# Attention with top-2 experts: each part of q and k stored once for all its copies, and the k load moved ahead of the last heads

### What does this kernel compute?

```python
# x: 16 x 512 x 128, H = 16 heads, D = 8, L = 64, 8 experts of width 256, top 2
Q = (x @ Wq.T).reshape(b, t, h, d)
latent_k, latent_v = x @ Wk_down.T, x @ Wv_down.T
q_lat = einsum('bthd,hdl->bthl', Q, q_to_latent)
logits = einsum('bthl,bsl->bhts', q_lat, latent_k) / sqrt(l)     # causal mask
attn = softmax(logits)
heads = einsum('bhtl,hld->bthd', einsum('bhts,bsl->bhtl', attn, latent_v), v_up)
x = layernorm(x + heads.reshape(b, t, h * d) @ Wout.T)
top_logits, sel = top_k(x @ w_gate, 2)
y = sum over the two chosen experts of softmax(top_logits) * ((silu(x @ w1) * (x @ w3)) @ w2)
x = layernorm(x + y)
```

### What was edited?

Each part is stored as soon as it is made, by one transfer that writes all its copies (the source is broadcast), so that a batch has three stores for q and three for k in place of six and six. The order of the parts in the stacks is changed so that the copies of a part stand at a constant pitch, and the order of the rows of the projections so that partition and row of memory run together. In SyncE's order the store of the third head group comes first, then the part stores with the loads of both stacks, and then the store of the fourth head group with what follows it. POOL makes the last part of k in slot (1, 0) and not in (1, 2).

```diff
-BLOCKS = ((0, 0, 0, 1, 1, 2), (0, 1, 2, 0, 1, 0))
+BLOCKS = ((2, 1, 0, 0, 0, 1), (0, 0, 0, 2, 1, 1))
...
-            def store_parts(b, w):
-
-                sp.wait_ge(s_parts, 2 * b.num + w + 1)
-                for place, p in enumerate(BLOCKS[w]):
-                    sp.dma_start(parts_dram[w][b.buf][place].rearrange("d h t -> h d t"), qk_parts[w][:, p, :])\
-                      .then_inc(s_pst[w][b.buf], 16)
+            def store_part(b, w, p):
+
+                sp.wait_ge((s_hi, s_mid, s_parts)[p], 2 * b.num + w + 1)
+                places = [n for n, part in enumerate(BLOCKS[w]) if part == p]
+                pitch = places[1] - places[0] if len(places) > 1 else 1
+                dst = parts_dram[w][b.buf][places[0]:places[-1] + 1:pitch].rearrange("n d h t -> (d h) n t")
+                src = qk_parts[w][:, p:p + 1, :].to_broadcast([P, len(places), T])
+                sp.dma_start(dst, src).then_inc(s_pst[w][b.buf], 16)
...
-                sp.wait_ge(s_pst[w][b.buf], len(BLOCKS[w]) * 16 * (b.round + 1))
+                sp.wait_ge(s_pst[w][b.buf], PARTS * 16 * (b.round + 1))
...
-                if far.exists:
-                    store_parts(far, 0)
-                    if not prev.exists:
-                        store_parts(far, 1)
                 if prev.exists:
                     store_heads(prev, 2)
+                if far.exists:
+                    for w, p in ((0, 0), (0, 1), (1, 0), (0, 2), (1, 1)):
+                        store_part(far, w, p)
+                    load_stack(far, 0)
+                    store_part(far, 1, 2)
+                    load_stack(far, 1)
+                if prev.exists:
                     store_heads(prev, 3)
-                if far.exists:
-                    load_stack(far, 0)
-                if prev.exists:
                     sp.wait_ge(s_hd[prev.buf], QUAD * 16 * (prev.round + 1))
...
-                if far.exists:
-                    if prev.exists:
-                        store_parts(far, 1)
-                    load_stack(far, 1)
...
-                        if (g, v) in ((0, 4), (1, 2)) and far.exists:
+                        if (g, v) in ((0, 4), (1, 0)) and far.exists:
                             last_part(g)
...
-                            wait(act, s_pst[w][before.buf], len(BLOCKS[w]) * 16 * (before.round + 1))
+                            wait(act, s_pst[w][before.buf], PARTS * 16 * (before.round + 1))
...
             def in_order(ap):
-                return ap.rearrange("p (e g d) -> p e g d", e=2, d=D)
+                return ap.rearrange("p (d e g) -> p e g d", e=2, d=D)
```

### Where does the old version spend its time?

One profiled execution on the slowest core, in us unless ns is written; L12 is line 12 of the kernel. 1 busy time (PEld: TensorE's weight loads), 2 busy tenths in 40 slices (PEclk: granted clock), 3 DMA queues, 4 the chain that ended last, 5 costly groups with the idle time before them and its releaser, 6 DMA issues. The chain is left out here.

```text
span 1191.4 us, 23945 instructions
## 1 busy us (share of the span) xinstructions
PE 873.2 (73%) x7455; PEld 447.5 (38%) x7456; DVE 714.8 (60%) x1753; ACT 597.4 (50%) x1355; POOL 541.2 (45%) x706
## 2 busy tenths in 40 slices
PE   3466867888778679687786887988239999999800
PEld 1223333434334334343343343322216666666500
DVE  2565657668668667685685766822245555555455
ACT  1115646646556456474564564654015555555537
POOL 3103324454554545544544445355335555555651
PEclk9958889879889899898897898876559999999955
DMA  3435268264363462643634526121112222222295
GB/s 94 87 77 116 69 156 210 74 157 122 84 174 90 119 142 84 147 119 81 172 92 118 136 68 155 36 72 56 49 55 77 73 73 74 72 73 71 60 258 165
DMA packets 122395, 125.33 MB, mean 105 GB/s; under 512 B 23979, under 2 KB 102317, under 8 KB 119232
## 3 DMA queue, kind: packets, MB, share of 16 engines
q1 hardware_dynamic: 113856, 107.22, 36.1%
q0 software_dynamic: 8448, 16.93, 4.6%
HBM read 59.13 MB, written 64.69 MB: 104 GB/s over the span
## 5 line engine op out<-in xcount | busy, mean ns | idle before, releaser
L710 ACT ACTIVATE probs<-score 128x512 f32<-128x512 f32 x640 | 364.4, 599 | 330.3 <-PE score L524 327.7
L848 DVE TENSOR_REDUCE part_max<-maxs 128x8 f32<-128x1024 f32 x320 | 386.0, 1217 | 229.0 <-PE maxs L576 227.9
L454 POOL TENSOR_SCALAR_AFFINE_SELECT probs<-probs 128x512 f32<-128x512 f32 (+1 forms) x320 | 175.0, 547 | 400.7 <-ACT probs L710 397.8
L549 PE MATMUL maxs<-k_stack,q_stack 48*128 48x512 bf16 (+3 forms) x1024 | 233.5, 335 | 130.1 <-DMA k_stack<-parts_k 117.2
L524 PE MATMUL score<-q_stack,k_stack 51*128 51x512 bf16 (+3 forms) x1024 | 265.1, 332 | 17.8 <-ACT probs L710 10.1
L601 PE MATMUL attn<-probs,v_aug 128*32 128x512 f32 (+3 forms) x2048 | 219.0, 504 | 1.8 <-POOL probs L454 1.8
L1099 POOL DMA_INDIRECT expert_results<-res,res_to x136 | 133.7, 983 | 120.9 <-DVE res_to L1228 101.5
L549 PEld LDWEIGHTS maxs<-k_stack,q_stack 48*128 48x128 bf16 x1024 | 73.5, 99 | 295.7 <-DMA k_stack<-parts_k 121.6
L574 PE MATMUL maxs<-ahead,rows_of 64*128 64x256 bf16 (+1 forms) x640 | 164.1, 276 | 0.0
L472 POOL DMA_INDIRECT expert_rows<-image,row_i x128 | 127.9, 999 | 41.8 <-issue 28.2
L1135 PE MATMUL psH<-w,rowsT 128*128 x272 | 141.3, 601 | 4.9 <-ACT rowsT L1179 4.6
(11 more groups left out here) (153 smaller groups left out, 1021.0 us busy)
## 6 DMA issues: line engine op xcount, KB each, us to landing
heads<-heads_out SPq DMA_DIRECT2D x64, 256.0 KB, 2.6
parts_q<-q_parts SPq DMA_DIRECT2D x96, 128.0 KB, 2.4
parts_k<-k_parts SPq DMA_DIRECT2D x96, 128.0 KB
q_stack<-parts_q SPq DMA_DIRECT2D x32, 384.0 KB, 5.9
k_stack<-parts_k SPq DMA_DIRECT2D x32, 384.0 KB, 6.4
rows<-expert_rows SPq DMA_DIRECT2D x136, 65.0 KB
ya<-expert_results SPq DMA_DIRECT2D x32, 256.0 KB, 5.4
x<-_attn_hidden_states_dram SPq DMA_DIRECT2D x16, 256.0 KB, 3.0
```

Of the source, the lines that this page charges most:

```text
L454: pool.affine_select(out=blocks, in_=blocks, compare_op=ALU.is_ge, fill=0.0, base=0, pattern=pattern, channel_multiplier=-1).then_inc(s_tr ...
L549: pe.matmul(bank[:, c0:c0 + P * (i + 1)], qs[lo:lo + MAX_ROW, HP * g + pr, P * i:P * i + P], ks[lo:lo + MAX_ROW, HP * g + pr, 0:P * (i + 1 ...
L710: act.activation(probs[:, g % 2, k, :], score[:, k % 2], ACT.Exp).then_inc(s_exp, 1)
L848: dve.tensor_reduce(part_max[:, kind, :, at:at + 4], maxs[:, (g * MB + m) % 2].rearrange("p c (i t) -> p c i t", t=P), AX.X, ALU.max)\
```

### How fast was the old version?

| | |
|---|---|
| median of the runs (lowest to highest) | 1195.66 us (1188.19 to 2581.01) |
| the profiled execution: its own time, span | 1193.19 us, 1191.4 us |
| PE busy | 873.2 us, 73% |
| DVE busy | 714.8 us, 60% |
| ACT busy | 597.4 us, 50% |
| POOL busy | 541.2 us, 45% |

### What did the forecast say?

PE's 6.7 us wait per batch for the k stack was the bound; late denominators, through DVE, would limit the gain to 1.9 us for 13 batches, 25 us, plus some 5 us: 1195.7 - 30, about 1166 us, range 1118 to 1196.

### Did it help?

The changed kernel takes 1200.58 us (median of 14 runs, 1196.73 to 1209.04) against 1192.81 us before. The prediction was 1166 us, with a range of 1118 to 1196. The profiled execution took 1207.15 us, with a span of 1205.0 us: it is 6.6 us longer than the median, where the one before lies at its median.

A forecast was written before the change was run, and what follows sets the result against it.

The forecast's parts named there:

- The k load: SyncE's queue: k load, at most 6.5 us, lands near 438.9, just before PE asks at 439; PE's 6.7 us wait almost vanishes.
- The head store: SyncE's queue: the last head store is issued after the k load, near 433, and lands behind it near 440.
- who waits for that store: After the last head store: only the denominators wait for it, and through them DVE, then PE until near 444.
- The denominators' chain: DVE: denominators come near 442, wanted at 437.63; after a 1.2 us reduction PE may write maxima near 444, not 446.
- The prediction's 2.1 us: Denominators: they need 2.1 us more after the last head store lands near 440, and come near 442.
- a gain of 1.9 us: Per batch: PE resumes near 444, not 446, saving 1.9 us for 13 batches, 25 us.
- The first batches: Start of the kernel: no heads are in the way there, a gain of some 5 us.

### Why was the prediction wrong?

**The k load was placed rightly.** The prediction held that the k stack, whose lateness stopped PE for 6.7 us per batch (87.5 us in 13 waits), would arrive just in time, since the parts are stored when made. It put the start of the k load 23 us into the batch. In the changed kernel the load starts 23.0 us into the batch and not 30.4, and from 120 us on PE doesn't wait for it at all; a single wait of 3.0 us stands between 100 and 120 us.

**The head store was placed rightly too.** The prediction let the fourth head store land some 31 us into the batch, behind the k load. In the batch read it is issued at 437.69, right after the k load's two transfers, and has landed by 444.50, 30.7 us in: at most 6.8 us, where the head stores before had a median of 2.6 us. The Trainium skill, DMA: Bandwidth & Descriptors, under Queues, rings and completion order, says that on each DMA engine descriptors are consumed in ring order. By that rule the store's descriptors wait for those of the loads ahead of it, and the trace agrees, with 6.8 us against 2.6.

**The step that failed is who waits for that store.** The prediction named one consumer, the denominators, and through them DVE. It left out ACT and so put its wait at nothing. Before ACT copies the first head group of a batch into its buffer, it waits until a counter shows all four head stores of the batch before; the slot that it writes was stored more than 30 us earlier, but the counter doesn't tell the stores apart. In the kernel before, the fourth store has landed by 430.39, when SyncE issues the denominator load, and ACT makes the copy without a wait at 432.91 (start, duration, line, transfer or instruction):

```profile
430.39 0.58 SPq L361 DMA_DIRECT2D denom<-heads  x1
432.91 0.60 ACT L738 ACTIVATE heads_out<-attn 128x512 f32<-128x512 f32 x1
```

So ACT comes to this copy 24.2 us into the batch (432.91 - 408.70), and the store was 2.5 us ahead of it. With the store landing at 31 us, a wait of 6 to 7 us could have been read from the trace before. The changed kernel showed 6.18 us in the batch read.

**The main cause, shown.** The changed kernel exchanges PE's wait for the k stack for ACT's wait on the head store: 80.7 us in 13 waits, 6.2 us each, with PE's waits on ACT up from 9.2 to 91.2 us. With the fourth head store issued ahead of the k load and nothing else altered, ACT's wait was 3.5 us and the kernel took 1125.22 us, 75 us less than the changed kernel's 1200.58 us and 5.5% less than the kernel before. With no transfer moved, but ACT's first copy waiting only for the three other stores, it took 1152.15 us, 48 us less. The first of these runs moves the store and the second only the wait, so the two together leave the wait on the shared counter as the cause.

**The denominators' chain was real, and mis-ranked.** The prediction let them land 33 us into the batch and hold DVE. They do land there: their load is issued 30.7 us into the batch and lands in 2.0 to 2.2 us. The prediction's 2.1 us was the least of a row with a median of 5.6 us, taken without a reason, and it came out right. But DVE doesn't wait, because it has already stopped behind PE, and PE behind ACT. Only with ACT's wait on the shared counter taken away do the denominators show: DVE waits 47.0 us for them, 3.6 us each. In that kernel eleven batches take 45.0 us each ((611.38 - 116.06) / 11), 2.6 us less than before the change, where the prediction had counted a gain of 1.9 us. Its 1152 us is also the nearest of those run to the predicted 1166 us, which counted only this limit. So the predicted gain was lost to an earlier and longer wait.

**Why it is slower and not equal.** The first batches do gain: the load of x that stands at 125.53 us before stands at 118.47 after, 7 us where the prediction had 5. Then eleven batches take 49.3 us each ((660.82 - 118.47) / 11) where they took 47.6 ((649.16 - 125.53) / 11). Before the change DVE finished its last maxima and the row maxima while PE waited for the k stack. ACT's new stop comes earlier, amid the third group, so that this work comes after it: PE now waits for the row maxima in each batch, 12.4 us in 14 waits against 0.8 us in one. That is 0.8 us per batch, of 1.7. Over the eleven batches PE also waits 6.7 us for POOL's normalized heads, where it did not before, and 7.2 us for DVE's maxima where it was 3.8, and its busy time is 414.4 us where it was 409.2. None of these was tested by a run of its own, so how the loss divides among them is open. The wait for the row maxima can't be the bound by itself, as 11.3 us of it are there in the kernel of 1125 us also. The 1.7 us come from one profiled execution, 6.6 us longer than the median of the changed kernel; by the medians the whole loss is 7.8 us.

**The merged and early stores are no loss.** With them, but heads and denominators ahead of the last k part and the k load as before the change, the kernel took 1146.48 us, 3.8% less than before. Merging and storing early were not run apart. It is the place of the k load ahead of the last head store that lost the gain.

### What carries over to other kernels?

When a transfer is moved ahead of another in one queue, list every wait on the one that now comes later, on all engines, and compare its new landing with the time at which each waiter comes to it, not only that of the consumer of its data. A counter shared by several stores makes the reuse of the first buffer wait for the last store; as long as all land early this costs nothing, and it becomes the bound once one of them is delayed. A transfer that others wait for can go into a gap of the queue: here SyncE had to wait for the store of the last k part to land before it could issue the k load. The head store put into this gap didn't delay that load (it starts 22.8 us into the batch, where it was 23.0) and gave 75 us.

### What did the runs show of the hardware?

- Merging cost little in landing. A store of three copies, 384 KB, took 2.5 us to landing (median), where one of the six 128 KB stores of q before took 2.4 us and the single 128 KB store of q that is left after the change 1.7 us. SyncE issued the three copies of k in 0.36 us where its six transfers took 3.86 us before, 0.64 us each. This line of the changed kernel's page has tile, queue, count, KB each and us to landing:

```profile
parts_q<-q_parts SPq DMA_DIRECT2D x16, 384.0 KB, 2.5
```

- What stood ahead in the queue counted for more in the landing than the size did. In the changed kernel the 128 KB store of the last q part landed in 1.7 us and that of the last k part, issued right behind the q loads, in 6.2 us (medians). The 32 KB denominator load landed in 2.1 us there, and in 6.2 us when it was issued right behind the k load (with the fourth head store ahead of that load).
- PE's granted clock falls in a stop and stays down after it, so that the work behind the stop runs slower too. Before the change it was 1.00 in the 23 us ahead of the 7 us stop, and 0.67 in the 9 us behind it, where a 512-column matmul took 0.60 us and not 0.39. The 0.67 is a mean of the two levels: 0.50, which is 1.2 GHz, from 443 to 452 us, and 1.00, which is 2.4 GHz, from 452 to 455. With the fourth head store ahead of the k load PE's waits at the corresponding place of the batch were only 1.69 and 0.88 us, and the 9 us around them had 0.88. Over eleven batches the clock was 0.88 before the change, 0.88 after it and 0.92 in that kernel, and PE was busy for 409.2, 414.4 and 407.5 us with the same matmuls: the clock is a small part of the differences in time. The rows are windows of the kernel before and then of that kernel: stretch, its length, busy time of PE, PEld, DVE, ACT and POOL, then the granted clock, the DMA share and GB/s.

```profile
416.00:439.00 23.00, 21.16 (x254) 10.52 (x246) 19.88 (x46) 16.20 (x32) 10.85 (x17) 1.00 0.58 142
439.00:446.00 7.00, 0.00 (x0) 0.00 (x0) 1.89 (x6) 0.38 (x1) 2.62 (x3) 0.70 0.72 138
446.00:455.00 9.00, 8.77 (x65) 4.03 (x65) 4.87 (x7) 4.20 (x8) 5.65 (x7) 0.67 0.34 112
```

```profile
446.00:455.00 9.00, 6.42 (x81) 3.47 (x77) 7.50 (x18) 4.93 (x10) 6.06 (x8) 0.88 0.66 138
```
